# Log densities from fp32 rows of x and its squares, loaded straight from DRAM

### What does this kernel compute?

```python
g = gamma_t[..., 0]
x2 = jnp.sum(xt * xt, axis=-1)
m2 = jnp.sum(mean_t * mean_t, axis=-1)
xm = jnp.einsum('bntd,ctd->bnct', xt, mean_t)
sq = x2[:, :, None, :] - 2.0 * xm + m2[None, None]
inv_var = 1.0 / (g * g)
lp = -0.5 * sq * inv_var[None, None] - D * jnp.log(g)[None, None] - 0.5 * D * LOG_2PI
entropy = logsumexp(lp, axis=2) - jnp.log(B)
V = OBS_W * obstacle_cost_stunnel(xt) + ENT_W * entropy
```

### What does the change do?

x is laid out on the host as 16 rows per chunk and loaded twice into the feature buffer, at rows 0 and 16. ACT squares rows 0 to 15 in place, in four pieces per chunk; POOL sets the 16 rows of ones once. The features and the block-diagonal matrix become fp32, with 48 rows instead of 112, and the coefficients are no longer split. The split of x, its store to DRAM and the spreading loads are gone. The obstacle steps on ACT and POOL move to later units.

```diff
-FROWS = 112
+FROWS = 48
-        with nc.sbuf_tensor("blockdiag", [P, TG, GROUP_T, C], F32R) as blockdiag:
+        with nc.sbuf_tensor("blockdiag", [P, TG, GROUP_T, C], F32) as blockdiag:
...
-        with nc.sbuf_tensor("features", [FROWS, 2, TG, BANK], F32R) as features:
+        with nc.sbuf_tensor("features", [FROWS, 2, TG, BANK], F32) as features:
...
-            def spread_features(c):
-                sp.wait_ge(sem("parts_high"), 2 * (c + 1))
-                sp.wait_ge(sem("parts_low"), 2 * (c + 1))
-                sp.dma_start(F_parts[c].rearrange("k p n -> p k n"), parts[:].bitcast(F32)).then_inc(sem("F_stored"), 16)
-                sp.wait_ge(sem("F_stored"), 16 * (c + 1))
+            def load_features(c):
                 if c >= 2:
                     sp.wait_ge(sem("lp_done"), 8 * (c - 1))
-                rows = F_parts[c].rearrange("k (r g) n -> k r (g n)", g=TG)
-                for at, k in ((0, 0), (16, 1), (32, 2), (48, 3), (64, 0), (80, 2)):
-                    sp.dma_start(features[at:at + 16, c % 2].bitcast(F32).rearrange("p g n -> p (g n)"), rows[k])\
+                for at in (0, 16):
+                    sp.dma_start(features[at:at + 16, c % 2].rearrange("p g n -> p (g n)"), t["xr"][:, c])\
                       .then_inc(sem(f"features{c % 2}"), 16)
...
-            low_parts(0, 0)
-            low_parts(0, 1)
-            pool.wait_ge(sem("chosen_ready"), 1)
+            for k in range(2):
+                pool.memset(features[32:FROWS, k], 1.0).then_inc(sem("ones_set"), 1)
+                pool.wait_ge(sem("ones_set"), k + 1)
+            pool.wait_ge(sem("coef_ready"), 1)
...
-            def high_x(c):
...
+            def square_x(c, i):
+                if i == 0:
+                    act.wait_ge(sem(f"features{c % 2}"), (c // 2 + 1) * FEATURE_LOADS * 16)
+                x = features[0:16, c % 2, :, i * P:(i + 1) * P]
+                act.activation(x, x, ACT.Square).then_inc(sem("x_squared"), 1)
...
             for n in range(UNITS + 1):
                 if n >= 1:
                     exp(n - 1)
-                if n == 2:
+                c, i = (n + 7) // 8, (n + 7) % 8
+                if 1 <= c < CHUNKS and i < 4:
+                    square_x(c, i)
+                if 5 <= n < 9:
+                    square_distance(0, (n - 5) // 2, (n - 5) % 2)
+                if n == 12:
                     softplus_abs(0)
...
                 if u % 8 == 0:
-                    pe.wait_ge(sem(f"features{c % 2}"), (c // 2 + 1) * 6 * 16)
+                    pe.wait_ge(sem(f"features{c % 2}"), (c // 2 + 1) * FEATURE_LOADS * 16)
+                if u % 2 == 0:
+                    pe.wait_ge(sem("x_squared"), i + 1)
...
             event(dve.scalar_tensor_tensor(coef, sq_a, cvec[:, 4:5], csum, ALU.mult, ALU.add), "coef_ready", 1)
-            dve.wait_ge(sem("coef_rounded"), 1)
-            link(dve.tensor_tensor(coef_low, coef, coef_high, ALU.subtract))
-            link(dve.tensor_scalar(chosen, coef_high, cvec[:, 5:6], None, ALU.mult))
-            event(dve.scalar_tensor_tensor(chosen, coef_low, cvec[:, 6:7], chosen, ALU.mult, ALU.add), "chosen_ready", 1)
```

More of the change, by code:

```diff
@@ L44 @@
 COEF_LOADS = 5
+FEATURE_LOADS = 2
 MOE_LOADS = 11
@@ L137, in bass_vit_tower @@
         xin = view(0, [TILES, L, 2])
-        xT = view(2 * K, [TOK])
         logmax = view(4 * K, [TILES, D])
@@ L146, in bass_vit_tower @@
         halved = [view(18 * K + k * BANK, [32, C // 2]) for k in range(3)]
-        xsquare = view(19 * K + BANK, [BANK])
         V = view(14 * K, [TILES, D])
@@ L196, in bass_vit_tower @@
         sb("place", [P, 4 * HALF - E * HID])
-        with nc.sbuf_tensor("features", [FROWS, 2, TG, BANK], F32R) as features:
[L199 to L203, removed]
+        with nc.sbuf_tensor("features", [FROWS, 2, TG, BANK], F32) as features:
+            with nc.sbuf_tensor("maxparts", [P, SLOTS, 2, 32], F32R) as maxparts:
+                with nc.sbuf_tensor("negident", [P, P], F32R) as negident:
+                    pass
         with nc.sbuf_tensor("wsel", [HID, 2, NL, GROUPS // 2, HID], F32) as wsel:
@@ L213, in bass_vit_tower @@
         inv, sq_a, sq_b, csum = (small[1][:, k * TG * C:(k + 1) * TG * C] for k in range(4))
-        coef, coef_high, coef_low, chosen = (small[2][:, k * TG * C:(k + 1) * TG * C] for k in range(4))
+        coef = small[2][:, 0:TG * C]
         duT = [small[0][:, k * QTOK:(k + 1) * QTOK].rearrange("p (j d) -> p j d", j=4) for k in range(2)]
@@ L241, in bass_vit_tower @@
         C_rows = nc.dram_tensor("C_rows", (OCTETS, STATES * CHUNK), F32).ap()
-        F_parts = nc.dram_tensor("F_parts", (CHUNKS, 4, P, BANK), F32).ap()
         joint = nc.dram_tensor("joint", (HID, NL, E, HID), F32).ap()
@@ L251, in load @@
                 sp.dma_start(dst, t[name]).then_inc(sem(group), 16)
[L253 to L258, removed]
-            def spread_features(c):
-                sp.wait_ge(sem("parts_high"), 2 * (c + 1))
-                sp.wait_ge(sem("parts_low"), 2 * (c + 1))
-                sp.dma_start(F_parts[c].rearrange("k p n -> p k n"), parts[:].bitcast(F32)).then_inc(sem("F_stored"), 16)
-                sp.wait_ge(sem("F_stored"), 16 * (c + 1))
+            def load_features(c):
                 if c >= 2:
                     sp.wait_ge(sem("lp_done"), 8 * (c - 1))
-                rows = F_parts[c].rearrange("k (r g) n -> k r (g n)", g=TG)
-                for at, k in ((0, 0), (16, 1), (32, 2), (48, 3), (64, 0), (80, 2)):
-                    sp.dma_start(features[at:at + 16, c % 2].bitcast(F32).rearrange("p g n -> p (g n)"), rows[k])\
+                for at in (0, 16):
+                    sp.dma_start(features[at:at + 16, c % 2].rearrange("p g n -> p (g n)"), t["xr"][:, c])\
                       .then_inc(sem(f"features{c % 2}"), 16)
-            spread_features(0)
-            spread_features(1)
+            load_features(0)
+            load(ident[:], "ident", "ident_loaded")
+            load_features(1)
+            load(xin, "x", "x_loaded")
             load(routes[:], "routes", "routes_loaded")
@@ L310, in _ @@
             load(iota16[:], "iota16", "moe_loaded")
-            spread_features(2)
-            spread_features(3)
+            load_features(2)
+            load_features(3)
             sp.wait_ge(sem("routes_loaded"), 16)
@@ L372, in link @@
                 pool.wait_ge(sem("pool_step"), step[0])
[L374 to L379, removed]
             def max_parts(u):
@@ L414, in centres_sum @@
                                    ALU.add).then_inc(sem("obs_done"), 1)
-            low_parts(0, 0)
-            low_parts(0, 1)
-            pool.wait_ge(sem("chosen_ready"), 1)
+            for k in range(2):
+                pool.memset(features[32:FROWS, k], 1.0).then_inc(sem("ones_set"), 1)
+                pool.wait_ge(sem("ones_set"), k + 1)
+            pool.wait_ge(sem("coef_ready"), 1)
             for g in (4, 6):
-                pool.tensor_tensor(blockdiag[:, g:g + 2], chosen[:, g * C:(g + 2) * C].rearrange("p (g c) -> p g c", c=C)
+                pool.tensor_tensor(blockdiag[:, g:g + 2], coef[:, g * C:(g + 2) * C].rearrange("p (g c) -> p g c", c=C)
                                    .unsqueeze(2).broadcast_to([P, 2, GROUP_T, C]),
@@ L423, in _ @@
                     .then_inc(sem("blockdiag_b"), 1)
-            low_parts(1, 0)
-            low_parts(1, 1)
             for n in range(UNITS + 2):
@@ L430, in _ @@
                     halve(n - 2)
-                if n == 1:
+                if n == 10:
                     distances(0)
-                if n == 5:
+                if n == 13:
                     inside(0)
-                if n == 7:
+                if n == 16:
                     softplus_sum(0)
-                if n == 9:
+                if n == 18:
                     centres_sum(0)
[L439 to L443, removed]
-                    distances(1)
[L445 to L449, removed]
+                if n == 23:
+                    distances(1)
+                if n == 25:
                     inside(1)
-                if n == 22:
+                if n == 27:
                     softplus_sum(1)
-                if n == 24:
+                if n == 29:
                     centres_sum(1)
@@ L517, in _ @@
                 act.dma_start(dst, t[name]).then_inc(sem("coef_loaded"), 16)
-            act.wait_ge(sem("ones_set"), 1)
-            act.dma_start(features[96:112].bitcast(F32).rearrange("p c g n -> p (c g) n"),
-                          ones[:].bitcast(F32).unsqueeze(1).broadcast_to([16, 2 * TG, BANK])).then_inc(sem("ones_set"), 16)
             act.preload_act_table_set("natural_log_exp_and_others")
-            def high_x(c):
[L524 to L539, removed]
+            def square_x(c, i):
[3 more added lines that the diff above has]
+                act.activation(x, x, ACT.Square).then_inc(sem("x_squared"), 1)
             def exp(u):
@@ L570, in log_sum @@
```

(49 more changed lines are left out.)

### Where does the old version spend its time?

One profiled execution on the slowest core, in us unless ns is written; L12 is line 12 of the kernel. 1 busy time (PEld: TensorE's weight loads), 2 busy tenths in 40 slices (PEclk: granted clock), 3 DMA queues, 4 the chain that ended last, 5 costly groups with the idle time before them and its releaser, 6 DMA issues.

```text
span 658.5 us, 6982 instructions
## 1 busy us (share of the span) xinstructions
PE 483.1 (73%) x2108; PEld 365.4 (55%) x2108; DVE 418.1 (63%) x504; ACT 297.1 (45%) x556; POOL 311.1 (47%) x234
## 2 busy tenths in 40 slices
PE   0076264738849899899899888999877648999930
PEld 0064153623227577677577784989855535656620
DVE  4165546585477998998899454123245667768756
ACT  2254343342396475665743012001142328989921
POOL 1369639493058899899889401000102003545510
PEclk9998766795659899799799955555555559999975
DMA  8898717100334233242243153200000000000001
GB/s 225 123 158 237 144 16 145 16 0 0 134 129 160 81 117 123 82 159 81 80 161 112 27 125 86 83 0 1 0 1 0 0 1 0 1 0 0 0 0 32
DMA packets 31327, 46.79 MB, mean 71 GB/s; under 512 B 7554, under 2 KB 25154, under 8 KB 28354
## 3 DMA queue, kind: packets, MB, share of 16 engines
q1 hardware_dynamic: 30306, 45.50, 26.2%
q10 hardware_dynamic: 992, 0.93, 0.7%
HBM read 38.95 MB, written 6.95 MB: 70 GB/s over the span
## 4 chain that ended last, share of the span: by engine, by line
PE 45%; issue 20%; POOL 14%; DMA 9%; DVE 9%; ACT 2%; SPq 1%; ACTq 0%; POOLq 0%; DVEq 0%
PE ps L908 18%; PE ps L1021 8%; POOL hx L501 6%; DMA features<-F_parts 6%; PE ps L925 5%; POOL arena L395 3%; DMA F_parts<-parts 3%; PE ps L998 2%; PE ps L916 1%; PE ps L1008 1%; POOL parts L378 1%; PE ps L859 1%; DVE arena L1225 1%; PE ps L863 1%; PE ps L868 1%
## 5 line engine op out<-in xcount | busy, mean ns | idle before, releaser
L668 ACT ACTIVATE arena<-arena,Aneg 128x252 f32<-128x252 f32 x256 | 102.6, 490 | 17.0 <-DVE scanbufs L1325 12.8
L471 POOL TENSOR_TENSOR scanbufs<-scanbufs,arena 128x1024 f32<-128x1024 f32 x32 | 75.7, 2366 | 47.2 <-DVE scanbufs L1325 47.2
L1325 DVE TENSOR_TENSOR_SCAN wsel<-arena,ps 128x1024 f32<-128x1024 f32 x32 | 72.5, 2266 | 10.5 <-PE ps L908 10.3
L471 POOL TENSOR_TENSOR wsel<-wsel,arena 128x1024 f32<-128x1024 f32 x32 | 76.9, 2403 | 4.2 <-DVE wsel L1325 4.2
L501 POOL TENSOR_TENSOR hx<-arena,hx 128x512 fp32r<-128x512 f32 x32 | 41.2, 1288 | 79.6 <-ACT hx L795 79.6
L1325 DVE TENSOR_TENSOR_SCAN scanbufs<-arena,ps 128x1024 f32<-128x1024 f32 x32 | 72.6, 2269 | 4.1 <-PE ps L925 3.8
L820 PE MATMUL ps<-blockdiag,features 112*128 112x256 f32 x128 | 24.9, 328 | 64.4 <-DMA features<-F_parts 64.4
L545 ACT ACTIVATE arena<-ps 128x1024 f32<-128x1024 f32 x32 | 32.7, 1023 | 71.3 <-PE ps L831 71.2
L908 PE MATMUL ps<-scanbufs,ident 128*128 128x256 f32 x256 | 64.1, 407 | 0.0
L1225 DVE TENSOR_REDUCE arena<-ps 128x32 f32<-128x1024 f32 x32 | 38.8, 1216 | 38.5 <-PE ps L820 38.5
L820 PEld LDWEIGHTS ps<-blockdiag,features 112*128 112x128 f32 x128 | 23.6, 234 | 68.5 <-issue 34.6
(11 more groups left out here) (209 smaller groups left out, 817.2 us busy)
## 6 DMA issues: line engine op xcount, KB each, us to landing
arena<-C_rows SPq DMA_DIRECT2D x16, 1024.0 KB, 4.9
wsel<-joint SPq DMA_DIRECT2D x64, 128.0 KB, 2.6
features<-F_parts SPq DMA_DIRECT2D x24, 256.0 KB, 8.7
F_parts<-parts SPq DMA_DIRECT2D x4, 1024.0 KB, 7.9
arena<-in_WrT SPq DMA_DIRECT2D x1, 2048.0 KB, 9.3
joint<-arena SPq DMA_DIRECT2D x1, 2048.0 KB, 7.3
w<-in_w SPq DMA_DIRECT2D x3, 512.0 KB, 5.9
arena<-in_xT SPq DMA_DIRECT2D x4, 256.0 KB, 5.2
```

The lines of the kernel that those rows point to most:

```text
L471: pool.tensor_tensor(x, x, c, ALU.mult).then_inc(sem(f"hC_ready{d}"), 1)
L668: ins = act.activation(decay[d][o % 2][:, :, n, lo:lo + L - 1], src[:, :, lo:lo + L - 1], ACT.Exp, scale=Aneg[:, d, e * STATES + n:e * STA ...
L1325: dve.tensor_tensor_scan(h_, a, x, 0.0, ALU.mult, ALU.add).then_inc(sem(f"scanned{d}"), 1)
```

### How long did it take before?

| | us |
|---|---|
| median of 3 runs | 663.0 (662.05 to 663.42) |
| the profiled execution's own time | 660.33 |
| its span | 658.5 |
| PE busy | 483.1 (73%) |
| DVE busy | 418.1 (63%) |
| ACT busy | 297.1 (45%) |
| POOL busy | 311.1 (47%) |

### What did the forecast say?

The prediction took TensorE in the log-density stage to be waiting for data, not arithmetic. Its terms, -48 for waits, +10 for fp32, +4 and -6 for POOL, summed to -40 us, giving 623 us, range 612 to 636.

### Did it help?

The kernel now needs 10.0% more time.

The changed kernel takes 727.97 us (727.23 to 729.77, 4 runs) beside 662.52 us for the kernel before (659.03 to 663.42, 4 runs): a ratio of 1.1003, with a 95% interval of 1.0957 to 1.1048. It is slower by 65 us. The profiled execution spans 725.4 us.

A forecast was written before the change was run, and what follows sets the result against it.

The forecast's parts named there:

- a unit goes from 1.73 to about 2.05 us: Log-density stage: fp32 matmuls on TensorE lengthen each unit, 32 x 0.3 = 10 us back.
- the clock as the way to be slower: Scan stage: more TensorE work brings the half clock there, +117 - 40, about 740 us; chance of slower 0.03.
- the 740 us: Total time if 32 scan groups of 3.65 us doubled at half clock; chance of slower 0.03.
- 0.91 us for four: Log-density stage: price of four fp32 matmuls, from 3.65 us for 16, where four took 0.65 us before.
- the first matmul near 16 us: Start of the log-density stage: first matmul near 16 us instead of 34.65, 18.5 us gained.
- The waits for spread rows: Log-density stage: TensorE stood idle 64.4 us for them; removing the DRAM round trip gains about 48 us in all.
- The work on ACT and POOL fits under the units: Log-density stage: 16 squares of about 1 us on ACT fit under; about 4 us of POOL's obstacle work shows.
- +4 us for obstacle work that waits for data had hidden: POOL, log-density stage: about 4 us of its 3.59 us obstacle pieces, hidden by DMA waits before, now shows.
- -6 us for the splitting that leaves: POOL, log-density stage: the splitting of x leaves the chain and gives 6 us back.
- What follows the stage moves as one block: After the log-density stage: everything shifts together by the stage's change, forecast as -40 us.
- -40 forecast: Whole kernel: sum of the terms, -48 + 10 + 4 - 6 = -40 us; chance of faster 0.96.
- the 1.73 us: Old log-density stage: time a unit took between the data waits, with POOL, DVE and PE nearly balanced.

### Why was the prediction wrong?

**The main cause: TensorE ran the log-density stage at 1.2 GHz, its lower level, because matmuls of 48 rows did not raise its clock.** The forecast was 623 us, by taking the stage's units at the upper level; the measured time is 728 us. (A unit is half of the time steps of 128 sequences: four log-density matmuls, then four matmuls of 128 rows that subtract the maximum, called the subtractions here.) Raising the rows of the same fp32 matmuls from 48 to 112, with the same sums, gave 637.5 us, a unit of 2.59 us instead of 5.72; leaving the 48 rows and running 86 matmuls of 128 rows ahead of the stage gave 642.4 us. So about 86 us hang on the clock alone; the 90 us of the run with 112 rows also hold the pauses at the switches between 48 and 128 rows, which are gone there. Three runs close the ways around: the old fp32r kernel, reading 48 of its 112 rows, stayed at the lower level too (four subtractions in 2.07 us, not 1.13; 675.6 us beside 662.75), so it is not fp32; 48 back-to-back matmuls of 48 rows ahead of the stage stayed at 0.43 us apiece (728.1 us), so it is not the pauses; and added rows with coefficients of zero, most of them filled with zeros, did nearly as well as added rows that count (639.1 us). The changed kernel itself bears this out: when its last twelve subtractions ran with no 48-row matmul between them, the clock rose within 3.7 us.

Why the number of rows matters stays open, and so does the number from which on it does. In the stage 48, 112 and 128 rows were tried, and the trace of the changed kernel adds 64: behind the stage 64-row matmuls run back to back for 14 us, and the granted clock stays at 0.50 (the window in us, then busy us of PE, PEld, DVE, ACT and POOL with counts, PEclk, DMA share, GB/s).

```profile
218.24 7.19 PE L802 MATMUL ps<-arena,WinT 64*128 64x512 f32 x8
225.23 7.03 PE L806 MATMUL ps<-arena,WinT 64*128 64x512 f32 x8
218.00:232.00 14.00, 14.00 (x18) 5.11 (x16) 4.00 (x8) 4.90 (x9) 1.79 (x1) 0.50 0.00 0
```

Rows are not all that counts either: further on, from 448 to 460 us, 128-row matmuls of another shape keep TensorE busy for 12.00 of 12.00 us, and the granted clock is 0.50 there too.

The step that failed is "a unit goes from 1.73 to about 2.05 us": it measured 5.72. It took the times of the old stage, where the clock had risen within the first units, with matmuls of 112 and 128 rows, and carried them to matmuls of another shape. I did name the clock as the way to be slower, but looked for it in the scan, as a loss brought on by more work; the 740 us that I gave there came near the 728 us measured by luck. The loss sat in the changed stage from its first matmul, as a gain that never came. The digit of the page could not have shown it: PEclk reads 1.00 in windows of the stage in which 512 columns took 0.43 us.

The Trainium skill, "TensorE: Matmul & The Clock Gate", in "What's actually happening", says that "activity releases the throttle". The traces here agree for the stage's matmuls of 112 and 128 rows and disagree for those of 48: TensorE was busy for 20.00 of every 20.00 us from 40 to 200 us and stayed at the lower level. The same page of the Trainium skill, in "Seeing it yourself", warns that clock events in traces have been seen to be unreliable. Here the rise on record at 203.2 us agrees with the starts of the matmuls; what misled is the 1.00 that stands ahead of the first event.

**The second fault: fp32's price was read at half.** The prediction took 16 records of the scan in 3.65 us for 16 matmuls, 0.91 us for four. They are eight matmuls, two records each: the stage now has 256 records where the code issues 128 matmuls. At the upper level, with 112 rows, a unit therefore takes 2.59 us, not 2.05; 32 x 0.54 = 17 us. (By the rows that it used, 0.91 - 0.65 us on top of 1.73 make 1.99; the 2.05 was a slip of 0.06.) The Trainium skill, "FP8 and Floating Point Precision", in "TensorE Precision Notes", gives four passes for true fp32. The trace agrees: 12 records in 2.59 us are 0.216 us each, which at 2.4 GHz is two passes of 256 columns, so four for a matmul.

**The start came later than forecast.** I expected the first matmul near 16 us and it came at 23.3: the coefficients, whose sums I took at 14.06 us as before, landed at 17.4 us instead of 9.1, with the loads of features, x and weights under way beside them. With the coefficients loaded first (and 112 rows) the first matmul came at 16.04 us, and the time was 630.7 us against 637.5 us.

**What held.** The waits for spread rows went, all of them: 64.4 us before, none after the first matmul. The work on ACT and POOL fits under the units, but at 5.72 us a unit that proves little: TensorE has no gap between 40 and 200 us. With 112 rows and 2.59 us a unit it waited for POOL five times, 3.8 us in all; the forecast's two terms for POOL (+4 us for obstacle work that waits for data had hidden, -6 us for the splitting that leaves) were not measured by themselves. What follows the stage moves as one block, 65.1 us later of the 66.9 us between the two profiled executions.

**The sum.** Put together: -40 forecast, +90 for the clock with the pauses, +17 for fp32, +7 for the start, in all +74 beside +65 measured. The 9 us too many are not assigned by a run. A reason is likely in the 1.73 us, which was the pace of the fastest units only: from its first matmul to its last subtraction (34.65 to 138.9 us) and without the later waits for data, the old stage took about 74 us, 2.3 us a unit on average, so there was idle time in it that dearer matmuls could fill.

### What carries over to other kernels?

Before carrying a matmul's time from one stage to another, ask at which clock level it ran and whether the new matmuls will raise the clock, above all if they use fewer rows of the array: compare the same untouched instruction in both traces (1.13 against 2.07 us), not the clock's digit. Rows that a matmul adds cost no time here and can hold zeros, so padding 48 rows to 112 turned a loss of 65 us into a gain of 22 to 23 us. And count records against the matmuls that the code issues before pricing one: an fp32 matmul leaves two.

### What did the hardware show that was not expected?

- Raising and holding differ: units of 48-row fp32 matmuls, each with four 128-row subtractions, never raised the clock in 176 us of unbroken work, but held it once 86 matmuls of 128 rows had raised it (1.13 us for four subtractions at 28.6 us and still at 97.2 us). Matmuls of 48 rows alone did not raise it in 20.8 us; whether they alone would hold it was not tried.
- Rows that add only zeros raise it as rows that count do: 2.59 us a unit either way.
- Switching between 48-row and 128-row matmuls costs about 0.2 us a switch at the upper level: 2.98 us a unit with two switches, against 2.59 us with 112 and 128 rows.
- Five small coefficient loads, issued in the first 3 us, landed at 17.4 us when features, x and weights were under way with them, and by 4.6 us when alone.
